# Delta rule on one core: projections set among the merging products, products turned round in the recurrence, block copies issued after the next head's sums

### What does this kernel compute?

```python
H, DK, DV = (12, 128, 32)
def short_conv(x, w):
    K = w.shape[1]
    T = x.shape[1]
    xp = jnp.pad(x, ((0, 0), (K - 1, 0), (0, 0)))
    y = xp[:, 0:T, :] * w[:, 0]
    for i in range(1, K):
        y = y + xp[:, i:i + T, :] * w[:, i]
    return jax.nn.silu(y)

def step(S, inp):
    qt, kt, vt, gt, bt = inp
    S = S * jnp.exp(gt)
    delta = (vt - kt @ S) * bt
    S = S + kt[:, None] * delta[None, :]
    return (S, qt @ S)

q = short_conv(hidden_states @ Wq, conv_wq)
k = short_conv(hidden_states @ Wk, conv_wk)
q = l2norm(q.reshape(B, T, H, -1))
k = l2norm(k.reshape(B, T, H, -1))
o = gated_delta_rule(q, k, v, g, beta)
```

### What was edited?

Seven parts, all in `layer1_delta_rule`:

- Projections 0, 1 and 2 of the head after next move from the recurrence into the merging stage; the others are spread over chunks 0 to 2, most as two halves, and chunk 3 has none.
- The 128x128 products of level 2 become products of 32x32 blocks, and the second level's 16 transposes are replaced by block products. U and L no longer have a second copy.
- In the recurrence the key and query products with S become one set of four with S as weights, and so does the product with U with R as weights; both results are then copied by ACT and turned back by TensorE.
- Of the two half sums of squares the second is formed ahead of the first correlation, and the last transposes of the first half sums come before the last chunk's product with U.
- The four scans of decays are spread over the first two chunks.
- The transposing copy of the inverted blocks goes from POOL to ACT, and the negating one is dropped.
- The transfers that bring the inverses back are issued after the raw blocks of the next head have been sent.

```diff
-            def gather_blocks(n):
+            def exchange(n, m):
+                sp.wait_ge(subst, STEPS * (n + 1))
...
+                sp.dma_start(u_blk.rearrange("j c s t -> (j c) (s t)"), blk[:].rearrange("p s t -> p (s t)")).then_inc(u_out, 16)
                 sp.wait_ge(turned_l, n + 1)
                 sp.dma_start(l_blk.rearrange("j c s t -> (j c) (s t)"), blkT[:].rearrange("p s t -> p (s t)")).then_inc(l_out, 16)
...
+                if m < D_H:
+                    spread_blocks(m)
+                if n:
+                    sp.wait_ge(solved, CH * n)
...
                 sp.wait_ge(l_out, 16 * n + 16)
...
+                back(L, l_blk, 0, l_back)
+                back(L, l_blk, 2, l_back)
                 sp.wait_ge(u_out, 16 * n + 16)
...
+                back(U, u_blk, 1, u_back)
+                back(U, u_blk, 3, u_back)
+                if m < D_H:
+                    load_blocks(m)
+                back(L, l_blk, 1, rest_back)
+                back(U, u_blk, 2, rest_back)
+                back(U, u_blk, 0, rest_back)
...
             def turn(m, q):
...
+                if form:
+                    sum_squares(q, 1)
                 if 1 <= m:
                     turn_out(m - 1, CH - 1)
-                if q < D_H:
+                if form:
                     correlate(q, 0)
-                    sum_squares(q, 1)
                     correlate(q, 1)
+                    turn_sums(q, 1)
...
+                if ahead:
+                    project(q + 1, 0)
+                if invert:
                     for i in range(BATCH):
                         level2_x(m, i)
+                if ahead:
+                    project_half(q + 1, 1, 0)
+                if invert:
                     for i in range(BATCH):
-                        level2_l(m, i)
-                    level2_u(m)
-                    level3(m)
+                        level2_lu(m, i)
+                if ahead:
+                    project_half(q + 1, 1, 1)
+                if invert:
+                    level3_x(m)
+                if ahead:
+                    project(q + 1, 2)
+                if invert:
+                    level3_u(m)
```

The new products of level 2, and those of the recurrence:

```diff
             def level2_x(n, i):
...
-                times(ORDER[i], AT[:, n % 2, :, :], L32).then_inc(x2, 1)
+                for c in range(CH):
+                    for j in (0, 2):
+                        last = nc.tensor.matmul(LB[b][q4[j + 1], c, q4[j]], AT[q4[j], n % 2, b * CH + c, q4[j + 1]], L[q4[j], b * CH + c, q4[j]], start=True, stop=True)
+                last.then_inc(x2, 1)
...
-                        for b in range(BATCH):
-                            last = nc.tensor.matmul(LB[0][:, b, 0:D_V], kq[:, n % KQ_BUFS, 0, b, c * P:(c + 1) * P], S[:, b, :], start=True, stop=True)
-                        last.then_inc(from_k, 1)
...
-                            last = nc.tensor.matmul(DB[32 * b:32 * b + 32, 0:P], S[:, b, :], kq[:, n % KQ_BUFS, 1, b, c * P:(c + 1) * P], start=True, stop=True)
+                            last = nc.tensor.matmul(DB[32 * b:32 * b + 32, 0:2 * P], S[:, b, :], kq[:, n % KQ_BUFS, :, b, c * P:(c + 1) * P], start=True, stop=True)
                         last.then_inc(from_q, 1)
...
-                        last = nc.tensor.matmul(LB[1][:, b, 0:D_V], U[:, b * CH + c, :], R[:, b, :], start=True, stop=True)
+                        last = nc.tensor.matmul(LB[1][32 * b:32 * b + 32, 0, :], R[:, b, :], U[:, b * CH + c, :], start=True, stop=True)
                     last.then_inc(solved, 1)
-                    if ahead:
-                        project(n + 2, 2 * c + 1)
+                    if fill:
+                        project_half(n + 2, 2 * c + 3, 0)
+                    turn_eps(n, c)
+                    if fill:
+                        project_half(n + 2, 2 * c + 3, 1)
```

And the recurrence on VectorE:

```diff
                     if c:
-                        dve.wait_ge(from_k, (CH - 1) * n + c)
-                        nc.vector.tensor_tensor(R[:], LB[0][:, :, 0:D_V], decays_of(0, n, c), ALU.mult).then_inc(rchain, 1)
+                        if ahead:
+                            tap(n + 2, 2 * c, 3)
+                            tap(n + 2, 2 * c + 1, 1)
+                            tap(n + 2, 2 * c + 1, 2)
+                        dve.wait_ge(fq_turned, (CH - 1) * n + c)
+                        nc.vector.tensor_tensor(R[:], DB[:, 2 * P:3 * P].rearrange("p (b v) -> p b v", b=BATCH), decays_of(0, n, c), ALU.mult).then_inc(rchain, 1)
...
-                    if ahead and c == 0:
-                        scan_decays(n + 2)
-                    dve.wait_ge(solved, CH * n + c + 1)
-                    nc.vector.tensor_tensor(eps[:], LB[1][:, :, 0:D_V], a[:, n % 2, :].rearrange("p (b c) -> p b c", b=BATCH)[:, :, c:c + 1]
+                        if ahead:
+                            convolve(n + 2, 1)
+                            scan_decays(n + 2, range(2))
+                    dve.wait_ge(eps_turned, CH * n + c + 1)
+                    nc.vector.tensor_tensor(eps[:], LB[1][:, 1, :].rearrange("p (b v) -> p b v", b=BATCH), a[:, n % 2, :].rearrange("p (b c) -> p b c", b=BATCH)[:, :, c:c + 1]
...
+                        if ahead and c < 2:
+                            scan_decays(n + 2, (2 + c,))
```

More of the change, by code:

```diff
@@ L1402, in layer1_delta_rule @@
         prod = kept.small[0:NB * TILES, :]
-        U32, L32, X2 = (kept.wide[:].rearrange("p (n t c) -> p n t c", n=3, t=TILES)[:, n, :, :] for n in range(3))
-        U, L = sb("U", [P, TILES, P]), sb("L", [P, TILES, P])
+        U, L, X2 = (kept.wide[:].rearrange("p (n t c) -> p n t c", n=3, t=TILES)[:, n, :, :] for n in range(3))
         X3 = X2
@@ L1443, in layer1_delta_rule @@
         ORDER = (0, 3, 1, 2)
+        STEPS = 2 * (BLK - 2) + 1
+        q4 = [slice(BLK * j, BLK * (j + 1)) for j in range(NB)]
         block = ctx.enter_context(nc.Block())
@@ L1480, in spread_blocks, with back @@
                 sp.dma_start(blk[:].rearrange("p s t -> p (s t)"), a_blk.rearrange("j c s t -> (j c) (s t)")).then_inc(blk_in, 16)
-            def gather_blocks(n):
+            def exchange(n, m):
+                sp.wait_ge(subst, STEPS * (n + 1))
+                if n:
+                    sp.wait_ge(rest_back, 48 * n)
+                sp.dma_start(u_blk.rearrange("j c s t -> (j c) (s t)"), blk[:].rearrange("p s t -> p (s t)")).then_inc(u_out, 16)
                 sp.wait_ge(turned_l, n + 1)
                 sp.dma_start(l_blk.rearrange("j c s t -> (j c) (s t)"), blkT[:].rearrange("p s t -> p (s t)")).then_inc(l_out, 16)
-                sp.wait_ge(inverted, n + 1)
-                sp.dma_start(u_blk.rearrange("j c s t -> (j c) (s t)"), blk[:].rearrange("p s t -> p (s t)")).then_inc(u_out, 16)
+                if m < D_H:
+                    spread_blocks(m)
+                if n:
+                    sp.wait_ge(solved, CH * n)
+                else:
+                    sp.wait_ge(zeroed, 2)
+                def back(tile, blocks, j, done):
+                    sp.dma_start(tile[q4[j], :, q4[j]], blocks[j, :, :, :].rearrange("c s t -> s c t")).then_inc(done, 16)
                 sp.wait_ge(l_out, 16 * n + 16)
[L1488 to L1491, removed]
                 sp.sem_inc(sp_carrier)
-                for j in range(NB):
-                    r = slice(BLK * j, BLK * (j + 1))
-                    sp.dma_start(L32[r, :, r], l_blk[j, :, :, :].rearrange("c s t -> s c t")).then_inc(l_back, 16)
+                back(L, l_blk, 0, l_back)
+                back(L, l_blk, 2, l_back)
                 sp.wait_ge(u_out, 16 * n + 16)
-                for j in range(NB):
-                    r = slice(BLK * j, BLK * (j + 1))
-                    sp.dma_start(U32[r, :, r], u_blk[j, :, :, :].rearrange("c s t -> s c t")).then_inc(u_back, 16)
+                back(U, u_blk, 1, u_back)
[5 more added lines that the diff above has]
+                back(U, u_blk, 0, rest_back)
             def store(n):
@@ L1526, in _ @@
                 load_gate(n)
-            load_decays(1, range(2))
             spread_blocks(0)
-            load_decays(1, range(2, BATCH))
+            load_blocks(0)
+            load_decays(1, range(BATCH))
             load_weights(2)
[L1531 to L1534, removed]
+            exchange(0, 1)
+            load_decays(2, range(BATCH))
             for n in range(D_H):
@@ L1538, in _ @@
                 if n + 1 < D_H:
-                    gather_blocks(n + 1)
+                    exchange(n + 1, n + 2)
                 if n + 3 < D_H:
[L1541 to L1545, removed]
+                    load_decays(n + 3, range(BATCH))
                 store(n)
@@ L1555, in _, with project_half @@
         def _(pe):
-            def project(n, f):
[L1557 to L1563, removed]
+            def project_half(n, f, k):
+                b, i = f // 2, f % 2
+                if k == 0:
+                    if f == 0 and n >= 2:
+                        pe.wait_ge(w_in[n % 2], 64 * (n // 2))
+                    if f >= 2:
```

(195 more changed lines are left out.)

73 lines of the change are left out of this document (41 added, 32 removed).

### Where does the old version spend its time?

One profiled execution on the slowest core, in us unless ns is written; L12 is line 12 of the kernel. 1 busy time (PEld: TensorE's weight loads), 2 busy tenths in 40 slices (PEclk: granted clock), 3 DMA queues, 4 the chain that ended last, 5 costly groups with the idle time before them and its releaser, 6 DMA issues. The chain is left out here.

```text
span 1740.9 us, 27074 instructions
## 1 busy us (share of the span) xinstructions
PE 1467.9 (84%) x10172; PEld 988.4 (57%) x10172; DVE 1061.8 (61%) x2457; ACT 668.3 (38%) x1321; POOL 636.5 (37%) x1037
## 2 busy tenths in 40 slices
PE   6899898899699969675999999999999987696872
PEld 4555554555366645234676657665776576564662
DVE  4666767665344445684777777777777731346543
ACT  3344444433222215542544554555445431122112
POOL 3110101000000000126866786768666871101443
PEclk7899999999899989898999999999999976798996
DMA  2000000000202011412044213432343113511454
GB/s 66 1 1 1 14 25 1 26 1 13 73 13 77 25 49 75 127 43 49 22 82 86 65 36 72 86 65 40 67 85 77 28 25 73 167 49 43 107 121 134
DMA packets 222483, 96.33 MB, mean 55 GB/s; under 512 B 165865, under 2 KB 211090, under 8 KB 222354
## 3 DMA queue, kind: packets, MB, share of 16 engines
q1 hardware_dynamic: 216978, 82.02, 19.8%
q0 software_dynamic: 5376, 12.59, 2.9%
HBM read 62.89 MB, written 31.69 MB: 54 GB/s over the span
## 5 line engine op out<-in xcount | busy, mean ns | idle before, releaser
L1911 DVE SCALAR_TENSOR_TENSOR carried_x<-d_prep,k_cw,carried_x 128x511 f32<-128x511 f32 (+2 forms) x288 | 214.5, 746 | 23.7 <-ACT carried_x L1761 16.7
L1887 POOL TENSOR_TENSOR d_blk<-d_blk,k_small 64x30 f32<-64x30 f32 (+4 forms) x360 | 202.2, 562 | 28.2
L1883 POOL TENSOR_TENSOR k_small<-d_blk 64x30 f32<-64x30 f32 (+4 forms) x360 | 192.1, 534 | 27.3
L1565 PE MATMUL d_prep<-k_hT,k_w 128*128 128x512 f32 x384 | 188.7, 615 | 15.9 <-DVE carried_x L1911 5.2
L605 DVE TENSOR_REDUCE a_top<-a_turn 128x4 f32<-128x512 f32 (+3 forms) x240 | 148.6, 651 | 54.2 <-PE a_turn L243 40.6
L466 ACT ACTIVATE a_probs<-a_acc 128x896 f32<-128x896 f32 x128 | 116.2, 916 | 110.0 <-PE a_acc L282 76.6
L1596 PE MATMUL d_prep<-d_kq 128*128 128x256 f32 x384 | 102.6, 408 | 49.3 <-DVE d_AT L1954 27.1
L528 POOL TENSOR_SCALAR a_stack<-a_parts 128x64 bf16<-128x64 bf16 x128 | 29.2, 262 | 241.8 <-DVE a_parts L590 241.8
L1596 PEld LDWEIGHTS d_prep<-d_kq 128*128 128x128 f32 x384 | 68.9, 196 | 84.3 <-DVE d_AT L1954 39.5
L1761 ACT ACTIVATE carried_x<-d_prep,k_cw 128x512 f32<-128x512 f32 x96 | 66.0, 687 | 125.2 <-PE d_prep L1565 124.9
L1565 PEld LDWEIGHTS d_prep<-k_hT,k_w 128*128 128x128 f32 x384 | 68.1, 197 | 76.8 <-issue 53.1
(11 more groups left out here) (357 smaller groups left out, 3299.0 us busy)
## 6 DMA issues: line engine op xcount, KB each, us to landing
d_alpha<-mid_alpha SPq DMA_DIRECT2D x48, 256.0 KB, 4.2
mid_x<-carried_x POOLq DMA_DIRECT2D x8, 512.0 KB, 3.4
carried_x<-mid_x SPq DMA_DIRECT2D x8, 512.0 KB, 3.9
mid_gate<-p_gate SPq DMA_DIRECT2D x4, 768.0 KB, 3.4
mid_v<-k_wide SPq DMA_DIRECT2D x4, 768.0 KB, 3.6
d_v_h<-mid_v SPq DMA_DIRECT2D x12, 256.0 KB, 6.6
d_gate_h<-mid_gate SPq DMA_DIRECT2D x12, 256.0 KB, 5.3
mid_a_blk<-d_AT SPq DMA_DIRECT2D x48, 64.0 KB, 2.4
```

The source lines that it names most:

```text
L1565: last = nc.tensor.matmul(PB[f % 2][:], w[:, n % 2, i, k, :], hT[:, k, b * T:(b + 1) * T], start=k == 0, stop=k == CK - 1)
L1883: nc.gpsimd.tensor_tensor(pr, blk[:, 0:t, t:t + 1].broadcast_to([lanes, t, m]), blk[:, t:t + 1, t + 1:BLK].broadcast_to([lanes, t, m]), AL ...
L1887: nc.gpsimd.tensor_tensor(blk[:, 0:t, t + 1:BLK], blk[:, 0:t, t + 1:BLK], pr, ALU.subtract).then_inc(subst, 1)
L1911: ins = nc.vector.scalar_tensor_tensor(dst, PB[f % 2][:, 0:T - j], cw[:, n % 2, f % 2, TAPS - 1 - j:TAPS - j], dst, ALU.mult, ALU.add)
```

### How long did it take before?

| what | value |
|---|---|
| median of 3 runs | 1740.89 us (1735.22 to 1741.97) |
| the profiled execution's own time | 1742.73 us |
| its span in the trace | 1740.9 us |
| PE busy | 1467.9 us, 84% |
| DVE busy | 1061.8 us, 61% |
| ACT busy | 668.3 us, 38% |
| POOL busy | 636.5 us, 37% |
| recurrences of all heads in the trace | 834.9 to 1483.1 us |
| in that stretch, busy: PE, DVE, ACT, POOL | 590.9, 447.1, 299.7, 448.6 us of 648.2 |
| in that stretch, granted TensorE clock | 0.95 |

### Did it help?

The kernel now needs 2.9% more time.

The changed kernel takes 1787.76 us in the median of 4 runs (1780.46 to 1805.35), the kernel before 1739.68 us (1735.22 to 1741.97): the ratio is 1.029, 95% interval 1.021 to 1.038. It is slower by 48 us. The profiled execution took 1780.46 us, its span is 1778.3 us.

What follows compares the result with a forecast made beforehand. TensorE was taken to bound the recurrence and most of the merging; per head -2.6 - 1.9 + 6.6 + 1 = +3 us, +30 over ten heads, less 3 for doubt, gave 1768 us, range 1722 to 1798.

Steps and rivals of the forecast that it cites:

- main cause: Ahead of the merging: inverses' transfers stand behind sending the next head's blocks, which waits for the last weighed sums (1163.6 us).
- Recurrence, forecast 26 us where 28.6 were: Recurrence of one head: three projections leave, products shrink, two ACT copies and turns join, VectorE sets chunks 1 and 2; -2.6 us.
- Earlier squares, forecast 1.9 us: Last chunk, ahead of the first weighed sums: starting the squares there gains another 1.9 us per head.
- First merging product later by 6.6 us: Before the merging: issues and landing put its first product at about 1169 instead of 1162.46 us; projection 0 fills only 2.
- Merging, forecast 14 us where 13 were: Merging of one head: small blocks save about 4 us of TensorE, projections put 4 back; +1 us in the sum.
- The sum: +3 us per head, ten heads, less 3: Whole kernel: -2.6 - 1.9 + 6.6 + 1 per head, +30 us over ten heads, less 3 for doubt, gives 1768 us.
- The way to the other side, 1710 us by a gain of 6 us more per head: Recurrence: 32x32 products stream side by side, TensorE alone bounds it; about 1710 us; chance of faster by over 0.5%: 0.25.

### Why was the prediction right in direction and short in size?

The prediction was 1768 us, in a range of 1722 to 1798; 1787.8 us were measured. Its direction and its main cause held. One of its terms, the merging, was wrong, in two ways that partly cancel: the block products save more than forecast, and the lower clock, which the forecast left out, costs still more. A second thing was not in the sum at all, what the change gives back in the last two heads.

**The main cause: the order of the transfers.** The inverses of a head are now fetched only after the next head's blocks have been sent, and these wait for the last weighed sums. TensorE stands still for 2.8 us in front of the merging, and then runs most of the merging at half its clock (13.7 of 17.3 us). With the inverses fetched first again and the rest of the change kept, the kernel took 1721.9 us, 0.986 of the kernel before; with the new order in the kernel before and nothing else, 1823.5 us, 1.044 of it. The other six parts of the change together are a gain of 1.4%, and the order costs about 4.4%, in either kernel.

**Recurrence, forecast 26 us where 28.6 were: held.** Counted from where the recurrence starts to the last output product, it takes 25.4 us. VectorE's taps do set chunks 1 and 2, where TensorE stops for 1.2 and 0.9 us for them; chunk 3, without projections, fell from 6.9 to 4.6 us.

**Earlier squares, forecast 1.9 us: held.** From the last output product to the end of the first weighed keys 9.4 us passed, now 7.05: 2.3 us less. That the earlier squares alone bring this was not tried.

**First merging product later by 6.6 us: nearly held.** From the end of the first weighed keys to the first merging product 5.7 us passed, now 11.7: 6.0 us more. They are a stop of 1.1 us for the last weighed sums, 2 us of projection 0, and behind it 2.8 us of standstill for the issues and the landing of the inverses.

**Merging, forecast 14 us where 13 were: the step that failed.** Counted like this, from the first merging product to the last copy behind it, 13.1 us became 17.2. Two errors lie in it. At full clock the merging takes only about 11.1 us (to the next product with U 11.5 us in a head of the kernel that fetches the inverses first again, and 11.2 in a head of the changed kernel with products that nobody reads put into the wait): the block products of level 2 save about 6 us (13.1 + 3.9 of projections - 11.1) and not 4. But the mean granted clock was 0.60, and that costs 6 us: with the wait of 2.8 us filled in this way, the kernel fell from 1.029 to 1.000 of the kernel before, and the merging of such a head from 17.3 to 11.2 us. The forecast counted the wait at its own length and did not ask what TensorE's clock would be behind it. Its prices came from rows at full clock, of a kernel that had no such wait.

**The sum: +3 us per head, ten heads, less 3.** Measured are -3.2 - 2.3 + 6.0 + 4.1 = +4.6 us per head, 46 us over ten heads, and -9 us in the last two heads, which the forecast did not count: without projections to fill, the smaller products shorten their merging and run-up. The span grew by 37 us, the median of the runs by 48. That 1788 us still lies within the range is in part luck: without these 9 us it would have been about 1797, against an upper bound of 1798.

**The way to the other side, 1710 us by a gain of 6 us more per head, did not come.** 32x32 products do stream fast, 64 instructions in 1.33 us, but the recurrence has not become bound by TensorE alone: TensorE is idle for 3.5 us in it, where it was idle for 0.1. What the smaller products do save, 6 us of the merging, shows only where the clock holds.

What stays open: why nearly the same stop for the weighed sums (2.1 and 2.2 us) costs the clock in seven of ten heads of the changed kernel with the inverses fetched first (0.90 in the run-up, the stage of the sums between recurrence and merging), and in two of ten of the changed kernel as it is. The 1721.9 us of the former, where 1690 to 1705 were expected, are accounted for to the upper end of that: the low clock in the run-up is 1.5 us in each of seven heads, and one merging of 17.2 us, in front of which TensorE had again stood still for 1.9 us because GpSimd's inverses came late, is 6 us, 16.5 us in all.

### What carries over to other kernels?

A wait in front of a dense stretch of TensorE has two prices, its own length and the lower clock behind it; here 2.8 us of wait brought 6 us of slower work per head. Products that nobody reads, put into the wait, bought most of the slower work back (1.029 became 1.000); not waiting bought more (0.986). When transfers of two stages share one queue, ask of each what it waits for before putting another behind it: data that had been ready for 8 us waited here for sums that it had nothing to do with (the Trainium skill, "DMA: Bandwidth & Descriptors", section "Rules for kernel authors", advises to issue a transfer early and to wait on it late; the changed order no longer issues early, and the trace shows a median of 2.3 us from issue to landing that nothing covers). And a change of several parts is worth splitting on the chip: here six of seven parts gain 1.4%, and the seventh takes it back three times over.

### What did the runs show of the hardware?

The lower clock does not slow every product alike. A stretch with the 96 instructions of 32x32 that form the second set of block products, in the changed kernel and, second, in the same kernel with the wait filled by three products that nobody reads:

```profile
1199.61:1201.95 2.34, 2.34 (x98) 2.28 (x97) 1.51 (x6) 0.80 (x3) 1.86 (x6) 0.50 0.72 182
1176.25:1177.78 1.53, 1.53 (x98) 1.49 (x97) 0.97 (x4) 1.33 (x5) 0.85 (x4) 1.00 0.77 180
```

At 0.50 they take 2.34 us, at 1.00 1.53 us, 1.5 times as long. The 32 instructions of 64x64 take 3.67 against 2.08 us, and a projection of 128x512 takes 3.66 against 1.98, each 1.8 times as long. What else paces the smallest ones was not tried. The first set of 64 instructions took 1.33 against 1.20 us, but most of it still ran at full clock.

The clock does not fall at once. The changed kernel, from its first merging product on, and then the kernel before with the new order of transfers, from the start of its standstill on:

```profile
1196.35:1197.24 0.89, 0.89 (x56) 0.89 (x58) 0.35 (x1) 0.40 (x2) 0.00 (x0) 1.00 0.99 134
1197.24:1210.89 13.65, 13.65 (x156) 8.16 (x149) 7.34 (x14) 5.67 (x17) 10.15 (x21) 0.50 0.86 182
1210.89:1213.62 2.73, 2.26 (x34) 1.94 (x33) 0.00 (x0) 2.11 (x5) 2.42 (x5) 1.00 0.10 19
```

```profile
1142.96:1145.29 2.33, 0.00 (x0) 0.00 (x0) 2.27 (x6) 0.00 (x0) 0.00 (x0) 1.00 0.17 28
1145.29:1155.53 10.24, 5.54 (x26) 5.54 (x27) 0.00 (x0) 1.09 (x5) 1.48 (x6) 0.50 0.77 137
1155.53:1167.76 12.23, 11.76 (x124) 10.50 (x124) 8.46 (x9) 6.05 (x16) 10.97 (x17) 1.00 0.69 139
```

In the changed kernel the clock still reads 1.00 through the 2.8 us in which TensorE stands still, and falls 0.9 us after the work is back; all of the low stretch of 13.65 us then lies in the merging. With the longer standstill of 7 us it falls inside of it, and of 10.24 us at the lower level TensorE works for 5.54.
